# Gate stage: sums of the second block moved behind its additions, last group of w3 as two groups of 256 columns

### Which function is being tuned?

```python
x = layernorm(x + conv(x, filt))                     # (4, 4096, 1024), 2048 taps
h = silu(lin(x, w1, s1)) * lin(x, w2, s2)            # the gate, 1024 -> 4096
h = gelu(lin(h, h1, s3))                             # 4096 -> 4096
h = gelu(lin(h, h2, s4))                             # 4096 -> 4096
x = layernorm(x + lin(h, w3, s5))                    # w3, 4096 -> 1024
# lin(x, w, s) = einsum('bsi,oi->bso', x, w) * s
```

### Which lines change?

The second block of each pass (r = 1) forms the weight sums of the third block only after its own additions of GP5, behind a drain. The row sums of block 0, which block 1 formed, are formed in block 2, ahead of those of block 1. In the last pass the last group of w3 (512 columns, 32 matmuls) becomes two groups of 256 columns in two banks, 64 matmuls in all, and VectorE multiplies and adds each half by itself.

```diff
--- before.py
+++ after.py
@@ -559,7 +559,14 @@
                 if last:
                     mm.then_inc(s_pw3, 1)
 
-
+            def w3_quarter(tl, dh, ic, h):
+                va = (V11 if tl < 4 else V12, XT[p] if tl < 4 else V22)
+                a, q = W3CELL[dh * 8 + ic // 4]
+                cols = slice(256 * h, 256 * h + 256)
+                mm = t.matmul(bank(tl - h)[:, cols], R[:, va[ic // NB], ic % NB, (tl % 4) * 128:(tl % 4 + 1) * 128],
+                              R[:, a, 4 * q + ic % 4, cols], start=ic == 0, stop=ic == NOG - 1)
+                if ic == NOG - 1:
+                    mm.then_inc(s_pw3, 1)
 
             early = [i for i in range(NOG) if i % NB < NB - 1]
             for tl in range(4):
@@ -577,6 +584,13 @@
             for dh in range(2):
                 for tl in range(4 if dh == 0 else 0, NTP):
                     w3_room(tl, dh)
+                    if p == NP - 1 and dh == 1 and tl == NTP - 1:
+                        for h in range(2):
+                            if h == 1:
+                                t.wait_ge(s_y, p * 16 + NTP + tl)
+                            for ic in range(NOG):
+                                w3_quarter(tl, dh, ic, h)
+                        continue
                     for ic in range(NOG):
                         if dh == 1 and tl == 0 and ic % 4 == 0:
                             t.wait_ge(s_w3[8 + ic // 4], 16 * (p + 1))
@@ -910,11 +924,13 @@
                     gate_end(p, r - 1)
                 elif p == 0:
                     stats(NT - 1)
-                if r + 1 < NB:
+                if r == NB - 1:
+                    wsum(p * 2 * HST)
+                elif not (r == 1):
                     gate_wsum(p, r + 1)
-                else:
-                    wsum(p * 2 * HST)
-                if 0 < r <= 12:
+                if r == 2:
+                    gate_sums(p, 0)
+                if 1 < r <= 12:
                     gate_sums(p, r - 1)
                 if n == 0:
                     normal(NT - 1)
@@ -923,6 +939,8 @@
                 add_w(n, r, e1[p], 5, 0, GP5)
                 add_w(n, r, ta, 5, 1, GP5)
                 v.drain()
+                if r == 1 and r < NB - 1:
+                    gate_wsum(p, r + 1)
                 gate(n, 2, ta, NB + r, G22, r, e1[p])
                 v.wait_ge(s_gp, NGG * n + GP4[1])
                 gate(n, 3, bank(6 * r + 1), NB + r, G21, r, tbb)
@@ -952,11 +970,14 @@
                                 v.wait_ge(s_x1T[i], 16 * (p + 2))
                             gate_wsum(p + 1, 0)
                         x1_sums(p + 1, (tl - 2) // 2)
-                    v.wait_ge(s_pw3, m + 1)
                     z = (ta, tbb)[m % 2] if m % 16 >= 14 else (c4, c3)[m % 2]
-                    v.tensor_mul(z, bank(tl), s3b[:, cols]).then_inc(s_y, 1)
-                    v.drain()
-                    v.tensor_add(y[tl][:, cols], y[tl][:, cols], z)
+                    for h in range(2 if m == 16 * NP - 1 else 1):
+                        o = slice(256 * h, 256 * h + 256) if m == 16 * NP - 1 else slice(0, 512)
+                        to = y[tl][:, dh * 512 + o.start:dh * 512 + o.stop]
+                        v.wait_ge(s_pw3, m + 1 + h)
+                        v.tensor_mul(z[:, o], bank(tl - h)[:, o], s3b[:, dh * 512 + o.start:dh * 512 + o.stop]).then_inc(s_y, 1)
+                        v.drain()
+                        v.tensor_add(to, to, z[:, o])
                     v.drain()
                     v.bn_stats(bsw[:, tl, 6 * dh:6 * dh + 6], y[tl][:, cols])
                     if dh == 1:
```

### Where does the old version spend its time?

The page is one execution under the profiler, slowest core; times in us unless marked ns, Lnnn a source line. Parts: engine busy times, 40 slices in busy tenths (PEclk is TensorE's granted clock), DMA queues, the critical chain, the costliest instruction groups (busy, mean ns, idle before and its releaser), DMA issues.

```text
span 2392.2 us, 30873 instructions; the slowest of 8 cores (2389.7 to 2392.2 us)
## 1 busy us (share of the span) xinstructions
PE 2372.2 (99%) x10942; PEld 1066.4 (45%) x10942; DVE 1379.3 (58%) x2159; ACT 553.7 (23%) x835; POOL 187.7 (8%) x359
## 2 busy tenths in 40 slices
PE   9999999999999999999999999999999999999998
PEld 3444444444444444444444444444444444444443
DVE  8987887544444845454437787545454844444434
ACT  5333455111111111111101455211111111111100
POOL 0000000000000000000100000000000000000100
PEclk9999999999999999999999999999999999999999
DMA  7675654454555555555694654455555555555591
GB/s 217 199 195 132 101 84 73 80 87 87 86 86 88 88 88 89 88 88 86 107 207 116 101 89 73 78 88 87 86 86 87 88 88 88 88 88 87 98 195 71
DMA packets 86598, 247.58 MB, mean 103 GB/s; under 512 B 24096, under 2 KB 24096, under 8 KB 86448
## 3 DMA queue, kind: packets, MB, share of 16 engines
q0 software_dynamic: 51008, 185.69, 46.6%
q1 hardware_dynamic: 35440, 59.91, 8.4%
HBM read 404.95 MB, written 20.97 MB: 178 GB/s over the span
## 4 chain that ended last, share of the span: by engine, by line
PE 94%; DVE 2%; DMA 1%; DVEq 1%; issue 1%; SPq 0%; ACT 0%; ACTq 0%; POOLq 0%
PE pp L534 63%; PE pp L449 15%; PE pp L557 9%; PE pp L328 2%; PE pp L329 2%; PE pp L330 2%; DMA stg<-x 1%; DMA x1f<-Pb 0%; DMA wq<-h 0%; DVE R L834 0%; DVE R L835 0%; DVE ws L823 0%; DVE R L833 0%; DVE R L832 0%; DVEq L643 0%
## 5 line engine op out<-in xcount | busy, mean ns | idle before, releaser
L534 PE MATMUL pp<-R,ws 128*128 128x512 bf16 x5120 | 1146.8, 379 | 0.4 <-DVE ws L823 0.4
L534 PEld LDWEIGHTS pp<-R,ws 128*128 128x128 bf16 x5120 | 500.9, 98 | 604.7 <-issue 0.9
L820 DVE TENSOR_TENSOR ws<-wq 128x512 bf16<-128x512 bf16 x256 | 108.5, 424 | 698.8 <-DMA wq<-h 389.4
L534 PE MATMUL pp<-R,wq 128*128 128x512 bf16 x2048 | 483.8, 379 | 0.0
L534 PEld LDWEIGHTS pp<-R,wq 128*128 128x128 bf16 x2048 | 200.4, 98 | 241.6
L1155 ACT ACTIVATE tb<-pp 128x512 f32<-128x512 f32 x64 | 38.2, 597 | 1043.3 <-PE pp L534 1043.3
L1301 POOL DMA_DIRECT2D wq<-h x256 | 135.1, 528 | 1453.1 <-PE pp L534 1371.8
L1096 ACT ACTIVATE R<-tb,scl_sb 128x512 bf16<-128x512 f32 x256 | 177.4, 718 | 228.6 <-DVE tb L851 191.2
L557 PE MATMUL pp<-R 128*128 128x512 bf16 x1024 | 221.3, 379 | 0.0
L823 DVE TENSOR_TENSOR ws<-wq 128x1024 bf16<-128x1024 bf16 x256 | 175.2, 685 | 0.0
L822 DVE TENSOR_TENSOR ws<-wq 128x1024 bf16<-128x1024 bf16 x256 | 175.2, 685 | 0.0
(11 more groups left out here) (131 smaller groups left out, 1674.9 us busy)
## 6 DMA issues: line engine op xcount, KB each, us to landing
wq<-h POOLq DMA_DIRECT2D x256, 512.0 KB, 5.7
R<-w POOLq DMA_DIRECT2D x62, 512.0 KB, 13.0
stg<-x SPq DMA_DIRECT2D x22, 1024.0 KB, 6.9
wq<-w POOLq DMA_DIRECT2D x34, 512.0 KB, 7.0
Rf<-x1f SPq DMA_DIRECT2D x16, 512.0 KB, 24.7
out<-Rf SPq DMA_DIRECT2D x32, 256.0 KB, 2.3
x1b<-x1b SPq DMA_DIRECT2D x16, 256.0 KB, 6.7
x1f<-x1f SPq DMA_DIRECT2D x8, 512.0 KB, 7.5
```

Source lines behind the costliest of these rows:

```text
L534: mm = t.matmul(bank(7 * rr + j), w[:, b * 128:(b + 1) * 128], R[:, a, 4 * q + b, :], start=q == 0 and b == 0, stop=q == 3 and b == 3)
L820: v.tensor_add(e[:, 0:512], quad(0, 1), quad(3, 4))
```

### What were the times without the change?

| | us |
|---|---|
| time, median of 3 (lowest) | 2393.45 (2393.29) |
| profiled execution, its own time | 2393.78 |
| its span, slowest core | 2392.2 |
| span of the 8 cores | 2389.7 to 2392.2 |
| TensorE busy | 2372.2 (99%) |
| VectorE busy | 1379.3 (58%) |
| ScalarE busy | 553.7 (23%) |
| chain that ended last: PE | 94% of the span |
| granted TensorE clock, mean | 0.998 |
| TensorE waits for the addition at L871 | 6.6 in 3 waits, longest 4.2 |
| TensorE waits for weight sums at L823 | 0.8 in 2 waits |

### What happened to the run time?

Run time stayed within half a per cent, up by 0.16%.

| | before | after |
|---|---|---|
| time, median of 20 executions, us | 2393.63 | 2397.39 |
| lowest, us | 2392.72 | 2396.68 |
| ratio of the times (95% interval) | | 1.0016 (1.0008 to 1.0023) |
| profiled execution, slowest core, us | 2392.2 | 2395.9 |
| spans of the 8 cores, us | 2389.7 to 2392.2 | 2391.1 to 2395.9 |

The change costs 3.76 us.

The account below looks back on a forecast made before the run. TensorE, busy in 99% of the span, was taken as the bound, so only its waits and the tail count. First pass 3.1 lost, second pass 0.3 lost, tail 0.7 won: 2.7 us slower, 2396.2 us, between 2392.6 and 2398.2.

Parts of the forecast that it names:

- Nothing won, 0.55 us lost at this point: First pass, third block: late fourth-block weights and two sets of row sums let TensorE go on at 256.9, 0.55 us later.
- The slow matmuls, 2.5 us: First pass: the 2.5 us of slow matmul rate after the second block's wait is paid after the third block's wait instead.
- First pass together: The first pass's gate as a whole: about 3.1 us lost.
- Second pass, 0.3 us: Second pass's gate: the 1.46 us wait goes, but two sets of row sums delay the third block's additions, 0.3 us lost.
- The end, 0.7 us won: Tail after the last matmul: only 256 of 512 columns left to multiply and add, half of 0.69 twice, 0.7 us won.
- The sum: Whole kernel: 3.1 + 0.3 - 0.7 = 2.7 us slower, 2396.2 us.
- The strongest other side: Fourth block's weights land some 8 us earlier, or third block's additions don't wait for them: 2384.5 us.
- Its second half: Third block's additions don't wait for the fourth block's weights: 4.22, 2.5, 1.5 and 0.7 us won, 2384.5 us.

### Why was the prediction right?

It said 2396.2 us, 2.7 slower than before; measured were 2397.39, 3.76 slower. The direction and the mechanism held on the slowest core; its terms were off by tenths of a us, the second pass by 0.8. It was worked out from the rows of core 0, and there it didn't come true: that core's weights landed at 245.36 us and not at 249.12, TensorE went on at 253.30 and not at 256.9, and the span is 1.1 us shorter than before. That the number came out is in part luck: the landing that it took, 249.12 us, held for the core that became the slowest (248.92 on core 4), while over the eight cores it lay anywhere from 245.36 to 250.31.

- **Main cause.** The change took the weight sums and row sums from ahead of the second block's additions, and TensorE's wait of 4.2 us there vanished. But the third block's additions stand behind the weight sums of the fourth block, whose weights land late in either kernel (those sums start at 247 to 250 us before and 245 to 250 after, by the core), and now behind two sets of row sums as well. On every core of the changed kernel TensorE goes on 7.94 or 7.95 us after that landing, on the slowest at 256.87 us after a wait of 6.07 us; before it was at the same point at 256.50, on the same core. With those weight sums, too, put behind the additions the kernel took 2390.01 us, 4.8 less than the kernel before on the same chip, and the wait was gone. With the row sums alone put behind them it took 2397.12, 2.3 above the kernel before on that chip, and waits of up to 4.05 us stayed. So the late weights ahead of the additions are the larger part, and the row sums added 3.7 of the 7.94 us.
- **Nothing won, 0.55 us lost at this point.** Measured 0.62 on core 4: 256.87 less 256.50, and 0.25 for the earlier start of the block before. The prediction had one more set of row sums (1.68 us) putting TensorE 0.55 us behind where it was; the set took 1.86 us, with its drain. It had TensorE waiting for 7.3 us from 249.6; it waited 6.07 from 250.80, since a wait of 0.87 us for ScalarE's copies came earlier in the block. That moved no end: the additions set it.
- **The slow matmuls, 2.5 us.** Said was that the wait's tail of slow matmuls is paid again behind the new wait. Right: 16 matmuls took 6.36 us against 3.46 at full clock, 2.9 us. Over the cores it was 1.7 to 2.9 us, and it did not grow with the wait. First pass together 3.52 us, where 3.1 was said. The granted clock over those 7 us was 0.52, mostly the level of 1.2 GHz, after 6.07 us without a matmul. The Trainium skill, "TensorE: Matmul & The Clock Gate", section "What's actually happening", names these two levels, 1.2 GHz after idling and 2.4 GHz when busy; the trace agrees, with 256.87 to 260.23 for eight matmuls, 0.42 us each.
- **Second pass, 0.3 us.** It was said that TensorE's wait of 1.46 us goes and that the extra row sums still put TensorE 0.3 us behind where it was. This was the term most mis-sized: 1.08 on core 4 and 0.81 on core 0. The step was the start of VectorE's work in the third block, which I left where it was and which comes 0.81 us later (30.85 us after the start of the gate, before 30.04): the weight sums put behind the second block's additions delay two gate products and the additions after them, so ScalarE's copies come late (TensorE waits 0.87 us) and the fourth block's weight sums start late, and each set of row sums has a drain of 0.2 us. Then 1.07 us are waited for the additions.
- **The end, 0.7 us won.** 0.54 measured, 2.75 us from the last multiplication to the last scaling where it was 3.29. Half the columns take 0.42 us and not half of 0.69. The 64 matmuls of 256 columns took 7.15 us, with the modelled end of the last one, as 32 of 512 do (7.21 in the gate), so their weight loads are covered. The same page of the Trainium skill, section "Wait — 56ns, not 53.3ns?", gives columns / 2.4 GHz + 2.5 ns from start to start, an estimate of 64 x 109.2 ns = 6.99 us, and the trace agrees.
- **The sum** by rows of core 4: 3.52 + 1.08 - 0.54 = 4.06 us, less 0.25 for the earlier start, 3.8; its spans differ by 4.3 (2391.6 and 2395.9), and 0.5 us of it is a longer wait for weight sums in the two stages behind the gate, h1 and h2 (0.2 before, 0.7 after). The new gate order alone, with the last group of w3 as it was, took 2398.05 and 2398.68 us, 3.2 and 3.9 above the kernel before on its chip, so the loss lies in the gate.
- **The strongest other side**, 2384.5 us if the fourth block's weights landed earlier or the additions didn't wait for them, did not come: in the changed kernel they landed 3.8 us earlier on core 0 and 3.3 on core 6, but 0.1 earlier on core 4, and 0.8 to 2.9 later on cores 1, 2 and 7. Its second half was tried, and took 2390.01 us. That is 4.8 us below the kernel before on its chip, where 8.9 was said. Of the 4.1 us between, 3.5 are TensorE's four waits of 0.87 us for ScalarE's copies (one behind each weight sum put behind the additions), of which I had priced none, 0.2 is the end, and 0.4 is left over.

### What carries over to other kernels?

A wait that is taken away on an engine hides the next one behind it: look up, at its absolute time, what the transfers ahead will deliver, and whether the engine, now earlier, gets there before them. Work moved back one block must not fall together with a wait for a transfer in that block; what the next product needs (here the additions) goes ahead of everything that waits for data of later blocks. Where the trace shows slow matmuls behind a wait, their cost moves with the wait (2.5 us behind the old one, 2.9 behind the new one on core 4), so it isn't won as long as one such wait is left. And where the metric is the slowest of several cores, take the times of transfers from all cores: the rows of one core show one landing out of a spread.

### What did the runs show of the hardware that was not expected?

- Two waits of the same length ended differently. In the kernel with the row sums put behind, core 0 waited 3.39 us and its next 16 matmuls took 3.46 us, at full rate, while core 2 waited 3.40 us and took 5.14. In the changed kernel core 0, after 3.32 us, took 5.14. After the waits of 0.87 to 1.9 us no slow matmuls were seen. What decides between the cores the traces do not tell.
- The same two loads landed at 245.36 us on core 0 and 250.31 on core 7 of one execution, issued at 237.2 and 238.7 us. In the kernel before the spread (246.95 to 249.89 us) was hidden, as TensorE came to this point only after the additions were done; in the changed kernel it becomes a spread of the spans, 2391.1 to 2395.9 us.
- Eight cores with TensorE busy in 99% of the span ran at a mean granted clock of 0.997 to 1.000.
